# Startup queue order, own values multiplied by VectorE, a tanh gate, and a new order of work in an eight-core Mamba-2, RWKV and expert kernel

## The chip, the cores and the metric

One Trainium2 chip, eight cores, one launch. Every core runs the same program on its own data and none talks to another. The metric is the device time of the slowest core in microseconds (us); runs of the kernel before and of the kernel after stand beside each other. The engines of a core are TensorE (PE in the rows, its weight loads PEld), VectorE (DVE), ScalarE (ACT), GpSimd (POOL) and SyncE (SP), which here only issues transfers.

## The reference

Two sequences (batch b) of T = 1024 tokens, model width D = 128, all float32. Four parts follow one another:

```
h = x;  twice:  h = h + out_proj(rms(ssm(silu(conv4(in_proj(layernorm(h)))))*silu(z)))   # Mamba-2, state 64, 4 heads
s1 = h + x;  x1 = layernorm(s1);  x2 = layernorm(x1 + ternary_down(gelu(ternary_up(rmsnorm(x1)))))
K = (mix of x2 with its neighbour) @ Wk, V, R alike;  e = clip(exp(K + decay terms), e^-20, e^10)
out_t = sigmoid(R_t) * (sum_{s<t} e_s V_s + u_t V_t) / (sum_{s<t} e_s + u_t)             # 1024 channels, RWKV-like
x3 = layernorm(x2 + out @ Wo + bo);  y = layernorm(x3 + sum over top 4 of 16 experts)
```

(The values of V and R come from mixes of neighbouring tokens as those of K do, and both have biases, bv and br.)

## The kernel before, in words

**Tiling.** Four cores share a sequence (NB = 2, NQ = 4). Each computes the two Mamba layers and the feed-forward part for all 1024 tokens of its sequence, and the attention and the experts for its own OWN = 256 tokens only. The two Mamba layers are cut into tiles of TT = 512 tokens, numbered n = 0 to 3 (layer n // 2), each of NC = 4 chunks of Q = 128 tokens, numbered g = 0 to 15. In a tile, `turn_in` transposes the normed input, `affine` (ACT) writes `u`, `project_dt`, `project_x` and `project_z` multiply it by `win`, `leave` (ACT) and three `convolution` steps for each of three parts (DVE) make the convolution, `softplus_in`/`softplus_out` the step sizes `a`, and `silu_*` (ACT) the activations. In a chunk, `steps` (POOL), `differences` (PE) and `between` (ACT) make the decay matrix L; `chunk_front` (PE, then DVE), `masked`, `decayed` and `fade` (POOL) and `chunk_back` (PE, then DVE) the scan; `turn_y`, `take_y`, `project_out` and `residual` the output. `ffn_*`, `gelu`, `hidden_*`, `x2_*` are the feed-forward part, in two tiles.

**Attention.** The past (up to six blocks i of 128 tokens, in halves h of 512 channels) goes through `keys(i, h)` (PE), `key_weights` (ACT, exp), `clip_weights` (DVE) and `gather` (PE), which adds the weighted x2 in three banks. `past` (DVE) multiplies these by Wv, `past_sums` (ACT) adds up over rows, `past_values` (DVE) finishes. The core's own tokens go through eight blocks f of 128 channels. `own_block(f)` and `own_decay(f)` (PE) make K, V and R; `own_now` (ACT, L1248 to L1254) leaves u's exp, `val` (V, scaled, bias added) and `er` (exp of -R); `own_past` (ACT) leaves e; `clip_own` (DVE, L1766) clips; `weigh_values` (POOL, L397) multiplies e and u by `val`; `scan_own` (DVE, L1778) runs the sums over time; `join_own` (POOL, L403) adds the current token; `gate_own` (DVE, L1771) makes 1 + exp(-R); `den_own` (DVE, L1786) multiplies it by the denominator; `own_inverse` (ACT, L1268, L1270) takes Ln and Exp(-1); `out_own` (DVE, L1792) multiplies by the numerator; `att_out(f)` (PE) projects.

**What sets the order.** Each engine runs a list of calls written out by hand, in order; semaphores join them. SP issues all loads from one queue: x (first half), cst, par, win of layer 0, row, x (second half), wout, win of layer 1, the two feed-forward weights, then 16 transfers called `late`, with 5.3 MB of the 7.1 MB. `stay_warm` (L780) is a 128-wide product whose result nobody reads, put in at 56 places of PE's list. ScalarE's function tables are loaded by hand by `tables(name)`. Six memsets of DVE (L1497 to L1501, `blank`) zero rows of bt, ct and btok ahead of everything.

## Time and profile before

| | |
|---|---|
| time, three runs | 209.78, 210.07, 212.76 us; median 210.07 |
| the profiled execution | 209.48 us; span of its slowest core (0) 206.9 us, 2.6 us around it |
| spans of cores 0 to 7 | 206.9, 204.8, 206.7, 205.0, 205.7, 205.3, 206.4, 204.4 us |
| granted TensorE clock of cores 0 to 7 | 0.991, 0.995, 0.989, 0.999, 1.000, 0.996, 0.989, 0.999 |
| busy, share of the span | PE 189.9 us (92%), DVE 163.6 (79%), ACT 123.0 (59%), POOL 101.6 (49%) |
| chain that ended last | PE 53%, DVE 20%, issue 11%, ACT 10%, DMA 3%, POOL 1% |

How to read it: PE is the busiest engine, but a busy PE is not proof that it bounds a stage, since its matmul records overlap (each is longer than the distance to the next) and `stay_warm` counts as busy. The stages are about: start to 24 us; Mamba from 24 to 100 us; feed-forward part mixed in from 100 to 140 us; own blocks and gathers from 144 to 171 us; finish of the attention to 186 us; experts to 207 us.

### The profile page before, as it was taken

Reading aid. Unit: us, or ns where it says so; the run is one execution under the profiler, and the core shown is the slowest. Engines: PE = TensorE matmul, PEld = TensorE weight load, DVE = VectorE, ACT = ScalarE, POOL = GpSimd, SP = SyncE. Lnnn points to the kernel's source line nnn. Section 1 sums busy time; section 2 is a strip of 40 time slices with the busy share of each in tenths; the row PEclk is TensorE's granted clock in tenths of the full one; section 3 lists DMA queues with packets and bytes.
Section 4 is the critical chain, followed back from the end, with each engine's and each line's share of the span. In section 5 each row is a group of like instructions: output and inputs, shape, how many; then the busy total and the mean of one; then the engine's idle time right before and its main releaser. Section 6 shows DMA issues by size and latency. Waiting matters only on the chain.

```text
span 206.9 us, 3827 instructions; the slowest of 8 cores (204.4 to 206.9 us)
## 1 busy us (share of the span) xinstructions
PE 189.9 (92%) x1148; PEld 151.3 (73%) x1148; DVE 163.6 (79%) x449; ACT 123.0 (59%) x306; POOL 101.6 (49%) x130
## 2 busy tenths in 40 slices
PE   7799999999999899999999889999999987787990
PEld 3457797887689678787789657976688786686880
DVE  6289299879899886977957871967689999984983
ACT  2269848862779747996556447534766438824430
POOL 0079649276477787509994036400275973520000
PEclk9999999999999999999999999969999999999999
DMA  5999900000000000000000000000000000000000
GB/s 130 303 313 272 337 26 2 2 3 0 2 3 0 0 0 3 3 0 0 3 0 0 5 0 2 0 0 3 2 0 0 3 0 2 3 0 0 0 0 25
DMA packets 3706, 7.49 MB, mean 36 GB/s; under 512 B 1507, under 2 KB 1763, under 8 KB 3559
## 3 DMA queue, kind: packets, MB, share of 16 engines
q1 hardware_dynamic: 3687, 7.26, 11.5%
q8 instruction: 9, 0.15, 0.3%
q14 instruction: 10, 0.08, 0.1%
HBM read 7.12 MB, written 0.13 MB: 35 GB/s over the span
## 4 chain that ended last, share of the span: by engine, by line
PE 53%; DVE 20%; issue 11%; ACT 10%; DMA 3%; POOL 1%; SPq 1%; DVEq 0%; ACTq 0%
DVE acc L1552 4%; PE p_y L615 4%; PE turn L723 3%; PE p_diff L585 3%; DMA row<-in_row 3%; PE turn L562 3%; PE p_out L637 2%; DVE run L1778 2%; PE p_ds L619 2%; PE p_diff L780 2%; PE p_y L610 2%; PE turn L736 2%; PE p_ds L813 2%; PE turn L680 2%; PE p_y L608 2%
## 5 line engine op out<-in xcount | busy, mean ns | idle before, releaser
L1552 DVE SCALAR_TENSOR_TENSOR acc<-turn,par,acc 128x511 f32<-128x511 f32 (+2 forms) x36 | 25.6, 741 | 2.1 <-ACT acc L1129 1.9
L336 POOL TENSOR_TENSOR mt<-gm,L 128x512 f32<-128x512 f32 x16 | 20.7, 1296 | 12.1 <-ACT decay L1137 6.3
L310 POOL TENSOR_TENSOR st<-a,cst 128x512 f32<-128x512 f32 x16 | 16.5, 1040 | 13.2 <-DVE a L1536 12.5
L397 POOL TENSOR_TENSOR w<-w,val 128x512 f32<-128x512 f32 x8 | 11.1, 1389 | 23.2 <-DVE w L1766 23.2
L1167 ACT ACT_TABLE_LOAD x14 | 18.0, 1283 | 0.2
L585 PE MATMUL p_diff<-st,cst 128*128 128x512 f32 x32 | 16.5, 597 | 0.0
L615 PE MATMUL p_y<-xdt,mt 128*128 128x64 f32 x128 | 16.1, 269 | 0.0
L615 PEld LDWEIGHTS p_y<-xdt,mt 128*128 128x128 f32 x128 | 15.6, 192 | 0.0
L403 POOL TENSOR_TENSOR w<-run,w 128x512 f32<-128x512 f32 x8 | 12.5, 1572 | 5.2 <-DVE run L1778 5.2
L1778 DVE TENSOR_TENSOR_SCAN run<-keep,w 128x514 f32<-128x514 f32 x8 | 13.7, 1727 | 0.0
L345 POOL TENSOR_TENSOR xdec<-xdt,decay 128x256 f32<-128x256 f32 x16 | 10.1, 630 | 7.2 <-ACT L L1142 5.3
L354 POOL TENSOR_TENSOR faded<-state,decay 128x256 f32<-128x256 f32 x14 | 9.0, 645 | 8.7 <-DVE state L1588 8.7
L637 PEld LDWEIGHTS p_out<-wout,yT 128*128 128x128 f32 x64 | 8.9, 191 | 4.5 <-ACT yT L1189 2.9
L562 PE MATMUL turn<-u,win 128*128 128x512 f32 x24 | 11.7, 595 | 0.0
L1142 ACT ACTIVATE L<-p_diff 128x512 f32<-128x512 f32 x16 | 9.4, 589 | 3.0 <-PE p_diff L585 2.0
L723 PE MATMUL turn<-watt,mix_k 128*128 128x512 f32 x18 | 10.2, 650 | 0.8 <-ACT ew L1246 0.8
L736 PE MATMUL turn<-vt,ew 128*128 128x129 f32 x72 | 10.0, 280 | 0.6 <-DVE ew L1726 0.6
L637 PE MATMUL p_out<-wout,yT 128*128 128x128 f32 x64 | 10.1, 280 | 0.5 <-ACT yT L1189 0.5
L619 PE MATMUL p_ds<-xdec,btok 128*128 128x256 f32 x32 | 10.4, 407 | 0.0
L736 PEld LDWEIGHTS turn<-vt,ew 128*128 128x128 f32 x72 | 9.2, 196 | 1.6 <-issue 1.4
L1129 ACT ACTIVATE acc<-turn,par 128x512 f32<-128x512 f32 x12 | 9.3, 771 | 1.4 <-PE turn L562 1.4
L610 PEld LDWEIGHTS p_y<-diag,xs 128*128 128x128 f32 x64 | 9.5, 191 | 0.7
(288 smaller groups left out, 546.3 us busy)
## 6 DMA issues: line engine op xcount, KB each, us to landing
watt<-in_watt SPq DMA_DIRECT2D x1, 1536.0 KB
win<-in_win SPq DMA_DIRECT2D x2, 322.0 KB, 6.3
x<-in_x SPq DMA_DIRECT2D x2, 256.0 KB, 4.3
wvn<-in_wvn SPq DMA_DIRECT2D x1, 512.0 KB
wo<-in_wo SPq DMA_DIRECT2D x1, 512.0 KB
gproj<-in_gproj SPq DMA_DIRECT2D x1, 512.0 KB
uproj<-in_uproj SPq DMA_DIRECT2D x1, 512.0 KB
dproj<-in_dproj SPq DMA_DIRECT2D x1, 512.0 KB
```

The source lines that it names most:

```text
L310: v.tensor_tensor(st[g % 2][:, :, :], a[n % 2][:, c, :].unsqueeze(2).broadcast_to([P, NH, Q]), tri.unsqueeze(1).broadcast_to([P, NH, Q]), ...
L336: v.tensor_tensor(mt[g % 2][:, :, :], gm[g % 2][:, :].unsqueeze(1).broadcast_to([P, NH, Q]), L[g % 2][:, :, :], ALU.mult).then_inc(mt_read ...
L562: mm(turns[XBANK[i]][:, :], win[:, n // NT, lo:lo + P], u[:, :], start=True, stop=True).then_inc(x_full[i], 1)
L585: mm(p_diff[:, :, :], low, st[g % 2][:, :, :], start=True, stop=True).then_inc(diff_full, 1)
L615: last = mm(p_y[:, 0, h, :], mt[b][:, h, :], xdt[b][:, h, :], start=False, stop=True, skip_group_check=True)
L619: mm(p_ds, btok[b][:, :], xdec[b][:, :, :], start=True, stop=True).then_inc(ds_full, 1)
L637: last = mm(p_o, yT[g % 2][:, i, :], wout[:, g // NK, i, :], start=(i == 0), stop=(i == 1))
L723: mm(p_keys[i][h], mix_k[:, k], watt[:, 0, n], start=True, stop=False)
L736: last = mm(m_at(f_), ew[i % 2][:, f_ * P:(f_ + 1) * P], vt[:, i, :], start=(i == 0 and f_ % FPB == 0), stop=(i == NPREV - 1), skip_group_ ...
L1167: act.preload_act_table_set(name + "_and_others")
L1552: v.scalar_tensor_tensor(acc[:, j, late:], turns[XBANK[i]][:, 0:TT - late], par[:, l, w:w + 1], acc[:, j, late:], ALU.mult, ALU.add).then_ ...
L1778: v.tensor_tensor_scan(flat(run[f_]), flat(keep), w4[f_][:, 0:2, :].rearrange("p a t -> p (a t)"), 0.0, ALU.mult, ALU.add)\
```

## The change

Four things, in the words of the code. (1) SP's queue: par and row are issued before cst, and everything from wout on only after `u_ready` reaches 1. (2) The six zero rows are set by GpSimd (`blank_rows`), after its first `diagonal(0)` and ahead of `steps(0)`. (3) Own values: V stays in its PSUM bank, which is now the other half of K's; DVE adds the bias and multiplies, reading the bank; ACT's `val` is gone. The gate is tanh, since sigmoid(R) = (1 + tanh(R/2))/2: ACT's Ln and Exp(-1) work on the denominator alone, DVE's gate multiplies (1 + tanh) into it. (4) All five hand-written lists are reordered. The number of `stay_warm` stays 56.

```diff
@@ SP
             sp.dma_start(x[:, 0:NC, :], d["x"][:, 0:NC, :]).then_inc(s_x0, 16)
+            sp.dma_start(par[:, :, :], d["par"]).then_inc(s_par, 16)
+            sp.dma_start(row[:, :, :, :], d["row"]).then_inc(s_par, 16)
             sp.dma_start(cst[:, :, :], d["cst"]).then_inc(s_cst, 16)
-            sp.dma_start(par[:, :, :], d["par"]).then_inc(s_par, 16)
             sp.dma_start(win[:, 0, :], d["win"][:, 0, :]).then_inc(s_win0, 16)
-            sp.dma_start(row[:, :, :, :], d["row"]).then_inc(s_par, 16)
             sp.dma_start(x[:, NC:, :], d["x"][:, NC:, :]).then_inc(s_x1, 16)
+            sp.wait_ge(u_ready, 1)
             sp.dma_start(wout_in, d["wout"]).then_inc(s_wout, 16)
@@ PE, own_block(f_)
                 at(pe, ev_ready, f_ - 1)
+                at(pe, prods_ready, f_ - 1)
+                mm(own_v[k], watt[:, 1, n], own_mix[:, 1, :], start=True, stop=True)
                 mm(own_k[k], watt[:, 0, n], own_mix[:, 0, :], start=True, stop=True).then_inc(k_full, 1)
 
                 at(pe, er_raw, f_)
-                mm(own_v, watt[:, 1, n], own_mix[:, 1, :], start=True, stop=True)
-                mm(own_r, watt[:, 2, n], own_mix[:, 2, :], start=True, stop=True).then_inc(vr_full, 1)
+                mm(own_r, watt[:, 2, n], own_mix[:, 2, :], start=True, stop=True).then_inc(r_full, 1)
@@ ACT, own_now(f_) and own_inverse(f_)
-                f(val[f_][:, :], own_v, ACT.Identity, scale=EPS_V, bias=apar[:, f_, C_BV:C_BV + 1]).then_inc(val_ready, 1)
-                f(er[f_][:, :], own_r, ACT.Exp, scale=-EPS_R, bias=nbr[:, f_:f_ + 1]).then_inc(er_raw, 1)
+                f(er[f_][:, :], own_r, ACT.Tanh, scale=EPS_R / 2, bias=hbr[:, f_:f_ + 1]).then_inc(er_raw, 1)
...
-                act.wait_ge(den_ready, f_ + 1)
-                f(er[f_][:, :], er[f_][:, :], ACT.Ln).then_inc(lden_ready, 1)
+                act.wait_ge(ab_ready, f_ + 1)
+                act.wait_ge(prev_step, len(m_banks) + 2)
+                e = w4[f_][:, 3, 1:]
+                f(e, e, ACT.Ln, scale=2.0 / EPS_V, bias=twice[:, f_:f_ + 1]).then_inc(lden_ready, 1)
                 act.wait_ge(lden_ready, f_ + 1)
-                f(er[f_][:, :], er[f_][:, :], ACT.Exp, scale=-1.0).then_inc(inv_ready, 1)
+                f(e, e, ACT.Exp, scale=-1.0).then_inc(inv_ready, 1)
@@ DVE (weigh_values was GpSimd's; gate_own and den_own as they were are gone)
+            def weigh_values(f_):
...
+                v.scalar_tensor_tensor(w[:, :, 0, :], own_v[f_ % 2].unsqueeze(1).broadcast_to([P, 2, OWN]), bve[:, f_:f_ + 1], w[:, :, 1, :],
+                                       ALU.add, ALU.mult).then_inc(prods_ready, 1)
...
+            def gate_own(f_):
+
+                dve.wait_ge(inv_ready, f_ + 1)
+                dve.wait_ge(er_raw, f_ + 1)
+                v.scalar_tensor_tensor(w4[f_][:, 3, 1:], er[f_][:, :], 1.0, w4[f_][:, 3, 1:], ALU.add, ALU.mult).then_inc(gate_ready, 1)
```

The parts of the new order that the prediction speaks of, in words. Start, PE: after `project_dt(0)` comes `project_x(0, 0)` at once (before: two stay_warms and part 2); DVE: `stats(1)` stands between `softplus_in(0)` and `softplus_out(0)` (before: after both); ACT: `silu_bc(0)` and `affine(1)` stand ahead of both `silu_z(0, *)`. ACT, later: `high_rows` right after `affine(2)`, `age_rows` between `take_y(14)` and `squares(15)`, where x2 of the first tile is on its way. DVE: `ternary(1)` moves from between `chunk_front(8)` and `chunk_front(9)` to after `ffn_low(0)`. Attention, PE: gathers (0, 0) to (2, 0) ahead of `own_block(0)`, and `own_block(7)`, `own_decay(7)` ahead of the last three gathers (before: `own_block(7)` after all gathers, `own_decay(7)` after four further stay_warms). DVE: scans 0 to 6 with the clips and products ahead of `past`, then product 7, scan 7, `past_values`, then gates and outputs in turn. ACT: `tables("exp")` ahead of `key_weights(3, 0)`, `tables("natural_log_exp")` ahead of `past_sums`, all `own_now` and `own_past` ahead of both; before, the two tables weren't loaded there, and `own_now(7)`, `own_past(7)` stood behind `past_sums`.

## Rows read from the trace of the kernel before

**Rows 1.** Stages, core 0: length, busy us (instructions) per engine, granted clock, DMA share, GB/s.
```profile
24.00:126.00 102.00, 98.82 (x630) 80.42 (x629) 85.73 (x256) 68.39 (x173) 63.59 (x86) 1.00 0.02 9
126.00:144.00 18.00, 17.68 (x109) 14.12 (x107) 11.09 (x32) 8.99 (x20) 3.85 (x4) 0.91 0.00 1
144.00:171.00 27.00, 25.82 (x142) 20.51 (x142) 24.10 (x29) 14.85 (x35) 17.60 (x12) 1.00 0.00 1
171.00:186.00 15.00, 11.63 (x93) 10.88 (x93) 14.56 (x32) 9.80 (x36) 5.79 (x5) 1.00 0.01 2
```

**Rows 2.** Timeline of the start: start us, duration us, engine, line, what [idle before].
```profile
5.61 1.11 DVE L1519 TENSOR_SCALAR xn<-x,mv,rs 128x128 f32<-128x128 f32 x4 [0.67 <-ACT rs L1090]
...
8.41 0.78 ACT L1110 ACTIVATE u<-turn,par 128x512 f32<-128x512 f32 x1 [2.84 <-DMA row<-in_row]
...
9.33 1.02 PE L551 MATMUL turn<-win,u 128*128 128x4 f32 x8 [1.34 <-ACT u L1110]
...
11.69 0.86 DVE L1509 BATCH_NORM_STATS2 bn<-x 128x6 f32<-128x128 f32 x4
...
12.75 6.24 DVE L1552 SCALAR_TENSOR_TENSOR acc<-turn,par,acc 128x511 f32<-128x511 f32 x9
...
21.65 0.38 PE L594 MATMUL p_gt<-ct,bt 128*128 128x128 f32 x2
```

**Rows 3.** Transfers: KB each, median us from issue to landing.
```profile
win<-in_win SPq DMA_DIRECT2D x2, 322.0 KB, 6.3
...
cst<-in_cst SPq DMA_DIRECT2D x1, 256.0 KB, 3.7
...
row<-in_row SPq DMA_DIRECT2D x1, 8.0 KB, 5.8
```

**Rows 4.** Groups by line and shape: count, busy us, mean ns, idle before and its cause.
```profile
L1778 DVE TENSOR_TENSOR_SCAN run<-keep,w 128x514 f32<-128x514 f32 x8 | 13.7, 1727 | 0.0
L1552 DVE SCALAR_TENSOR_TENSOR acc<-turn,par,acc 128x511 f32<-128x511 f32 x12 | 8.9, 741 | 1.9 <-ACT acc L1129 1.9
...
L386 POOL MEMSET keep<- 128x514 f32 x1 | 0.5, 527 | 7.9 <-DVE s L1606 7.9
...
L1167 ACT ACT_TABLE_LOAD x14 | 18.0, 1283 | 0.2
```

**Rows 5.** Timeline of own blocks 0 and 1, VectorE and GpSimd.
```profile
149.24 1.22 DVE L1778 TENSOR_TENSOR_SCAN run<-keep,w 128x514 f32<-128x514 f32 x1
150.38 0.39 DVE L1766 TENSOR_SCALAR w<-w 128x512 f32<-128x512 f32 x1
150.69 1.35 DVE L1771 TENSOR_SCALAR er<-er 128x256 f32<-128x256 f32 x1
...
150.53 1.36 POOL L403 TENSOR_TENSOR w<-run,w 128x512 f32<-128x512 f32 x1 [1.50 <-DVE run L1778]
```

**Rows 6.** Timeline of PE: own block 2, half gathers, keys, own block 4.
```profile
150.02 0.59 PE L749 MATMUL p_y<-own_mix,watt 128*128 128x256 f32 x2
...
151.43 0.61 PE L736 MATMUL turn<-vt,ew 128*128 128x129 f32 x4
151.88 0.61 PE L736 MATMUL p_diff<-vt,ew 128*128 128x129 f32 x4
...
153.76 1.02 PE L723 MATMUL turn<-watt,mix_k 128*128 128x512 f32 x2
...
154.85 0.59 PE L749 MATMUL p_y<-own_mix,watt 128*128 128x256 f32 x2
```

**Rows 7.** Timeline from the last gather to the last output, VectorE and ScalarE.
```profile
170.80 0.56 DVE L1752 TENSOR_TENSOR prod<-turn,wvn 128x384 f32<-128x384 f32 x1 [0.40 <-PE p_diff L736]
...
183.93 1.66 DVE L1792 SCALAR_TENSOR_TENSOR w<-w,prev,er 128x256 f32<-128x256 f32 x4
...
175.84 0.40 ACT L1268 ACTIVATE er<-er 128x256 f32<-128x256 f32 x1
...
176.60 0.40 ACT L1268 ACTIVATE er<-er 128x256 f32<-128x256 f32 x1
```

More of the change, by code:

```diff
@@ L418, in gated_wout, with blank_rows @@
                         .then_inc(prep_ready, 1)
+            def blank_rows():
+                for w in btok:
+                    v.memset(w[:, DS:], 0.0).then_inc(rows_set, 1)
+                pool.wait_ge(rows_set, 2)
+                pool.wait_ge(zeros_set, 4)
+                for w in (*bt, *ct):
+                    v.memset(w[DS:, :], 0.0).then_inc(rows_set, 1)
+                pool.wait_ge(rows_set, 6)
             v.memset(eps[:, :], LN_EPS).then_inc(zeros_set, 1)
@@ L839, in _ @@
             stay_warm(p_out)
+            differences(1)
+            sums(0)
             stay_warm(p_out)
+            differences(2)
             project_z(0, 0)
@@ L954, in _ @@
             turn_y(14)
+            stay_warm(flat4(p_diff), G)
             project_out(14)
@@ L1050, in _ @@
             att_out(3)
-            stay_warm(turns[1])
             att_out(4)
@@ L1340, in _ @@
             rstd(2)
+            squares(4)
             affine(2)
+            high_rows()
+            gated_rstd(4)
             take_y(4)
             between(6)
+            leave(2, 0)
             softplus(2)
-            squares(4)
-            gated_rstd(4)
             leave(2, 2)
-            leave(2, 0)
+            take_y(5)
             squares(5)
+            gated_rstd(5)
+            between(7)
             leave(2, 1)
-            age_rows()
-            between(7)
-            gated_rstd(5)
+            between(8)
+            squares(6)
             decays(2)
-            take_y(5)
-            between(8)
+            gated_rstd(6)
             tables("silu")
@@ L1362, in _ @@
             silu_z(2, 0)
+            squares(7)
             silu_z(2, 1)
+            take_y(7)
             tables("natural_log_exp")
-            squares(6)
-            gated_rstd(6)
             between(9)
-            squares(7)
             gated_rstd(7)
-            take_y(7)
+            rstd(3)
+            between(10)
             squares(8)
-            rstd(3)
-            take_y(8)
-            between(10)
             gated_rstd(8)
             affine(3)
+            take_y(8)
+            leave(3, 0)
             between(11)
             squares(9)
+            leave(3, 1)
+            take_y(9)
+            softplus(3)
             gated_rstd(9)
-            leave(3, 0)
-            high_rows()
-            softplus(3)
-            take_y(9)
+            tables("silu")
             leave(3, 2)
+            silu_z(3, 0)
             squares(10)
-            leave(3, 1)
-            gated_rstd(10)
-            tables("silu")
-            silu_z(3, 0)
             silu_x1(3)
+            silu_bc(3)
             take_y(10)
-            silu_bc(3)
             silu_x0(3)
@@ L1404, in _ @@
             squares(12)
+            take_y(12)
+            between(15)
+            ffn_high(0)
             gated_rstd(12)
-            take_y(12)
             tables("gelu")
-            ffn_high(0)
-            squares(13)
             gelu(0, 0)
@@ L1417, in _ @@
             gated_rstd(13)
-            between(15)
             gated_rstd(14)
-            hidden_root(0)
+            x2_rstd(0)
             take_y(14)
-            x2_rstd(0)
+            age_rows()
             squares(15)
@@ L2001, in _ @@
             residual(5)
+            convolution(2, 0, 1)
             convolution(2, 0, 2)
             chunk_back(7)
+            chunk_front(8)
+            residual(6)
             thresholds(2)
             ternary(0)
-            chunk_front(8)
-            ternary(1)
             chunk_front(9)
-            residual(6)
             chunk_back(8)
-            chunk_front(10)
             residual(7)
@@ L2014, in _ @@
             normed(3)
+            chunk_front(10)
             chunk_back(9)
```

484 lines of the change are left out of this document (233 added, 251 removed).

## The prediction, as put on record before the kernel after had run

> **What bounds the kernel now.** I read the busy times by stage first. From 24 to 126 us PE is busy 98.8 of 102.0 us, from 126 to 144 us 17.7 of 18, from 144 to 171 us 25.8 of 27 [rows 1]: these three stages run at PE's pace, and there an order can win no more than PE's idle time, 3.2 + 0.3 + 1.2 us, except where it also moves a PE job elsewhere. From 171 to 186 us it is the other way round: PE has only 11.6 us of work in 15, stay_warms included, while DVE has 14.6 [rows 1]. That stage is a chain through DVE and ACT. The start is a chain too, and the timeline shows its first wait: the normed input is done at 6.72 us (5.61 + 1.11), but ACT writes u only at 8.41, after 2.84 us in which the last thing it missed was the transfer of row [rows 2]. So I look at four places: start, the PE-bound middle, own blocks, finish.
>
> **Start.** Row's landing took 5.8 us, that of cst 3.7 [rows 3]; row was there at 8.4 [rows 2], so it left SP at 2.6 as the fifth transfer, which puts an issue at about 0.5 us. Row is now third, 1 us earlier, and without the 322 KB of win ahead of it. With par and row landed by 5.5 us, ACT can start u when PE's transposes end, which I put 0.4 us behind the normed input, at 7.1. So u is there at 7.9 and not at 9.2: 1.3 us. What may take from this: cst is now issued about 1 us later, at 2.1, so lands near 5.8; the first of four normed inputs is there at about 5.9 (5.61 and a quarter of 1.11); and win was 6.3 us on its way in the middle of two [rows 3], its nearest bound, so that it lands at 2.6 + 6.3 = 8.9 in the bad case and has to be there at 8.0. Bounds for u: 0.3 to 1.3 us.
> Behind u: `project_dt(0)` takes 1.0 us (9.33) and the convolutions start at 12.75 [rows 2], 3.4 us later. Now part 0 is projected at once and `stats(1)` (four of 0.28, 11.69 to 12.55) isn't in front of them on DVE. With u at 7.9: product 8.05 to 9.1, part 0 to 9.9, `leave` to 10.9, convolutions from 11.0, which is 1.75 us earlier. Nine take 6.24 [rows 2], so they end at 17.2. ACT then does `silu_bc(0)` without `silu_z(0, 0)` ahead of it (about 0.5 us), so `chunk_front(0)` runs at 19.5 instead of 21.65: 2.1 us. The six zero rows cost GpSimd 0.53 us each at most, by a memset of the same width [rows 4], 3.2 us, and as little as nothing if it is faster; they lie between 6 and 10 us, while GpSimd waits for `a` (about 11). Cover gone, they would delay `steps(0)`. The transfers held until u start 4.4 us later (7.9 for about 3.5). Before, a DMA share of 0.02 over 102 us [rows 1] says that some 2 us of them were left at 24 us; so they now end near 31. `decay_rows`, the first to want them all, stands behind seven of sixteen chunks, not before 40 us: covered by 9 us at least, and what is late there stops ACT's `high_rows` and the own blocks' inputs. Wout and the feed-forward weights are the first four of the held ones, issued by 10 us; with 6.3 us [rows 3] they are there near 17, ahead of `magnitudes` at 21. I take **-2.0 us** (bounds -0.8 and -2.3).
>
> **Middle, 24 to 144 us.** No product is added or dropped, `stay_warm` stays at 56. At best all 3.5 us of PE's idle time go [rows 1]. One change points that way: `ternary(1)` no longer stands before `chunk_front(9)` on DVE. Two point the other way. `high_rows` (ACT, 1.0 us) now waits for DVE's `decay_rows` with `take_y(4)`, `between(6)` and `leave(2, 0)` behind it, for whom PE waits. `age_rows`, another 1.0 us of ACT that was hidden, stands in the chain x2, transpose, `x2_leave(0)`; ACT is idle a third of this stage (68.4 of 102 us busy) [rows 1], so I count half of these 2 us as late. I can't follow 120 moved calls, so I take **-0.5 us**, bounds -2.5 and +2.5.
>
> **Own blocks and gathers, 144 to 171 us.** PE: a block with its decay is 1.41 us (150.02 to 151.43), half a gather 0.45 (151.43 to 151.88), so a gather 0.90, a keys 1.09 (153.76 to 154.85) [rows 6]. From own_mix on (144.4) the new list has 8 blocks, 5 keys, 7 gathers: 11.3 + 5.5 + 6.3 = 23.1 us, gathers end 167.5 at best, before 170.8 [rows 7]. One block (1.3) came in, two gathers (1.8) went to the time in which PE waited for own_mix.
> DVE could stop that, since PE's block f now waits for product f-2. DVE loses the eight gates and gains eight products of 512 that read a bank: the convolution step, PSUM and SBUF in, is the nearest, 0.74 alone [rows 4] and 6.24 / 9 = 0.69 in a row [rows 2]; so +5.5. The other side of it: two operations that DVE has slowed. After scan 0 GpSimd runs a join of 1.36 from 150.53; DVE's clip, begun before it, takes 0.39 on twice the elements, the gate begun after it 1.35 [rows 5]. A scan takes 1.22 undisturbed [rows 5], 1.73 on the mean of eight [rows 4], so eight lost 4.1 us. GpSimd now has only the joins, half of its 16 operations, so half of such losses go.
> The Trainium skill ("SBUF — State Buffer", Who interferes with whom) has it that a VectorE instruction with two SBUF inputs, or a two-port mode, contends with GpSimd, and one with at most one SBUF input doesn't. The trace agrees for the gate, 1.35 us beside a join. By this rule the new product, with one input in PSUM, would run at its 0.69 beside a join.
> DVE's sum: it can start clip 0 when two blocks (2.6), a decay (0.1) and ACT's exp (0.4) are through, 147.6. To `clip_weights(5, 1)` it has six clips (0.35), six products (0.68), six scans (1.17) and six key clips (0.4): 2.1 + 4.1 + 7.0 + 2.4 = 15.6, ends 163.2 with no contention; five joins that each hold it up to 1.1 us give 168.7, and a gather behind gives 169.6. Block 7 waiting for product 5 in that case puts PE at 171.5. Between 167.5 and 171.5 I take 169.3, so **-1.5 us** (bounds -3.3 and +0.7).
> The two table loads are 1.28 us each by their row, which shows only 0.2 us of idle time ahead of 14 [rows 4]. The first falls between `values_leave(1)` and the keys that ACT needs next, and ACT is busy only 14.9 of 27 us here [rows 1]; the second after `own_past(7)`, near 166, with ACT's next input, the first product of `past`, at 169. Uncovered, both together would cost 2.6.
> The Trainium skill ("ScalarE: Activation LUTs", What ACT_TABLE_LOAD costs) puts a switch at about 1.28 us of load and 1.38 us of drain, 2.66 in all. No run so far shows such a drain; by it the two would be 5.3 us, the second still inside its gap.
>
> **Finish, 171 to 186 us.** Before: 170.80 to 185.59, 14.8 us [rows 7], with block 7's clip, scan and both gates in it and GpSimd between. Now, from the first product of `past` (0): ACT's sums of 0.29 each from 0.6 to 3.0, then inverses every 0.76 us (175.84, 176.60) [rows 7], the last at 3.1 + 8 x 0.76 = 9.2, then a gate and an output, 0.8: 10.0. DVE: `past` to 1.9, product 7 and scan 7 to 3.8, a join that holds the first gate to 5.1, then sixteen of 0.40: 11.5. The longer is DVE's, 11.5 at most, 10.2 without the join. I take 11.3: **-3.5 us** (bounds -4.6 and -2.5). Experts: the same calls, 0 (bounds 0.3 either way).
>
> **Sum.** -2.0 - 0.5 - 1.5 - 3.5 = -7.5 us. The profiled execution's own time is 209.48, so 202.0. It lies 0.6 below the median of the runs, 210.07, which I leave in the range.
>
> **Rivals.**
> *A, the forecast:* each of the four terms near its value: 200 to 204.5. Chance 0.50.
> *B, more comes loose:* PE's waits in the middle go as well (3.5 us, not 0.5), or the fall of the granted clock to 0.91 from 126 to 144 us [rows 1] is absent; 197.5 to 200. For it: core 0 has that fall. Against: the cores at a mean clock of 0.999 or 1.000 end only 1.2 to 2.5 us earlier. 0.12.
> *C, DVE becomes the bound of the own blocks:* five products more, each join still in the way, blocks wait for f-2. Own blocks +0.7 instead of -1.5, finish as said or 1 less: 203.5 to 206. For it: DVE 24.1 of 27 us busy. Against: half of GpSimd's work there is gone. 0.17.
> *D, the new order gives the start back:* ACT's `high_rows`, `age_rows`, or a list entry whose partner is late by 0.3 to 0.5 us, a few times over 120 us; +2.5 instead of -0.5 and half of the start: 205 to 209. For it: every idle us of PE here counts fully. 0.14.
> *E, slower:* the clock. A mean of 0.91 over 18 us [rows 1] is 3.2 us at the lower level, 1.2 GHz, in a stage in which PE had hardly a gap. The new list keeps PE waiting where blocks depend on DVE. Every us of PE-bound work at half clock costs 0.5; the gain of 7.5 is used up once 15 us more run at the lower level, all of the own blocks; 209.5 to 213. Against: the finish, with PE busy 11.6 of 15 us, is at 1.00 [rows 1]. 0.07.
> That the change doesn't do what it says (row not the last that u waits for) is in the start's bound: with par, xn or cst last, 0.8 us of gain at least is from `stats(1)`.
>
> **How the numbers follow.** Likeliest 202.0. Range 199 to 207: it leaves out half of B (0.06), half of D (0.07) and E (0.07), 0.20. What a measurement of this kernel tells from no change is about 2%, below 205.9 or above 214.3. Faster by over 2%: A, B, most of C (0.14) and 0.01 of D, 0.77. Within 2%: 0.03 of C, 0.13 of D, 0.02 of E, 0.18. Slower: 0.05. For A alone the range is 200 to 204.5.
>
> **What would show each step.** Start: u at 7.9 with ACT no longer waiting for row, convolutions at 11.0, `chunk_front(0)` at 19.5. Middle: distance from `chunk_front(0)` to own_mix, before 144.4 - 21.65 = 122.8, now about 122.3; 125 would mean D. Own blocks: from own_mix to `past` 24.9 instead of 26.3, products at 0.7 us beside joins; products at 1.3 or blocks waiting for products would mean C. Finish: 11.3 instead of 14.8, ACT's inverses without a gap. A granted clock under 0.9 over the own blocks would mean E. The prediction is wrong if the distance in the middle grows by over 3 us, or if `past` starts later after own_mix than before.

## The result and the profile after

| | before | after |
|---|---|---|
| time, four runs each | 209.78 to 212.76, median 210.47 us | 202.19 to 203.25, median 202.39 us |
| profiled execution; span of its slowest core | 209.48; 206.9 (core 0) | 202.42; 200.6 (core 3) |
| spans of cores 0 to 7 | 204.4 to 206.9 | 200.3, 200.1, 199.9, 200.6, 200.3, 200.0, 200.5, 199.7 |

The ratio is 0.961 (95% interval 0.953 to 0.969): faster. 202.0 was predicted, with a range of 199 to 207. Of the 7.1 us between the profiled executions 6.3 lie in the span and 0.8 around it (2.6 us before, 1.8 after). Of the experiments below, 23 of the 53 executions of kernels with VectorE's products are left out, in which at least two cores took about 220 us or more at a granted clock of 0.81 to 0.87 (no execution of the 14 with GpSimd's products or of the 39 of the kernel before beside them did so, and nothing here explains it), and five that came out over 1.5% above the fastest of their kernel, at 206.2 to 209.3 us; of the profiles of after_again and gate_exp the six other cores are read.

Four windows of the kernel after, core 3, which answer to [rows 1]. Columns: window, length, then busy us (instructions) of PE, PEld, DVE, ACT, POOL, granted clock, DMA share, GB/s.

```profile
24.00:126.00 102.00, 99.22 (x625) 79.73 (x623) 85.70 (x255) 68.27 (x173) 68.72 (x91) 1.00 0.07 22
126.00:144.00 18.00, 17.80 (x120) 14.80 (x120) 11.98 (x37) 10.79 (x22) 3.52 (x4) 1.00 0.00 1
144.00:168.50 24.50, 24.36 (x133) 19.65 (x133) 20.00 (x29) 15.05 (x32) 8.33 (x7) 1.00 0.00 1
168.50:179.60 11.10, 9.70 (x82) 9.13 (x82) 10.89 (x28) 8.97 (x32) 2.52 (x2) 1.00 0.01 2
```

The middle looks as before, except that the clock of 0.91 from 126 to 144 us is gone. The own blocks take 24.5 us with PE 99% busy, the finish 11.1 us.

The timeline of the start, to hold against [rows 2], and the landings, which answer to [rows 3]:

```profile
3.76 0.87 DVE L1504 BATCH_NORM_STATS2 bn<-x 128x6 f32<-128x128 f32 x4 [2.36 <-DMA x<-in_x]
5.58 1.11 DVE L1514 TENSOR_SCALAR xn<-x,mv,rs 128x128 f32<-128x128 f32 x4 [0.67 <-ACT rs L1086]
7.15 0.64 PEld L537 LDWEIGHTS turn<-cst,xn 128*128 128x128 f32 x4 [1.78 <-DMA cst<-in_cst]
...
8.12 0.78 ACT L1106 ACTIVATE u<-turn,par 128x512 f32<-128x512 f32 x1 [2.58 <-PE turn L537]
...
11.95 6.64 DVE L1547 SCALAR_TENSOR_TENSOR acc<-turn,par,acc 128x511 f32<-128x511 f32 x9
...
20.73 0.46 PE L589 MATMUL p_gt<-ct,bt 128*128 128x128 f32 x2
```

```profile
cst<-in_cst SPq DMA_DIRECT2D x1, 256.0 KB, 5.0
par<-in_par SPq DMA_DIRECT2D x1, 21.0 KB, 2.6
row<-in_row SPq DMA_DIRECT2D x1, 8.0 KB, 2.9
```

Row no longer holds u up. PE's transposes wait for cst, which was issued at 2.1 and took 5.0 us, so u starts only 0.3 us earlier than at 8.41.

The other cores of the same two profiles give the next table. In it u is the start of ACT's u, cf0 that of `chunk_front(0)`, x2t that of `x2_turn(0)`, ob that of `own_block(0)`, past that of the first product of `past`, outs the end of the last `out_own`. All are read from each core's timeline; us between two landmarks.

| | u | u to cf0 | u to x2t | x2t to ob | ob to past | past to outs | outs to end |
|---|---|---|---|---|---|---|---|
| before, cores 1, 3, 4, 5, 7 | 7.30 to 8.59 | 13.2 | 109.2 | 25.70 | 26.2 to 26.3 | 14.8 | 21.2 |
| before, cores 0, 2, 6 | 8.01 to 8.41 | 13.2 | 109.2 | 26.9 to 27.0 | 26.3 | 14.8 | 21.2 to 21.35 |
| after, all cores | 7.21 to 8.12 | 12.6 | 109.5 | 26.4 | 24.5 | 11.07 | 21.0 |

In these two profiles the cores of one kernel agree from u on within 0.15 us, except where the granted clock falls between 132 and 140 us. Three cores had that before and none after. Core 0 before, windows with the columns as above:

```profile
134.00:136.00 2.00, 2.00 (x13) 2.00 (x14) 1.25 (x7) 1.24 (x5) 0.00 (x0) 0.69 0.00 0
136.00:138.00 2.00, 2.00 (x4) 0.87 (x4) 1.46 (x10) 0.00 (x0) 0.00 (x0) 0.50 0.00 0
```

So a core's time here is the landing of its transfers, plus a fixed chain, plus such falls. The slowest core counts, and without a fall the chain from u to the end became 4.7 us shorter: 109.2 + 25.7 + 26.25 + 14.8 + 21.2 = 197.1 against 109.5 + 26.4 + 24.5 + 11.07 + 21.0 = 192.5.

VectorE and GpSimd in the own blocks, to hold against [rows 5]:

```profile
148.94 1.23 DVE L1779 TENSOR_TENSOR_SCAN run<-keep,w 128x514 f32<-128x514 f32 x1
150.09 0.40 DVE L1763 TENSOR_SCALAR w<-w 128x512 f32<-128x512 f32 x1
150.25 1.37 POOL L395 TENSOR_TENSOR w<-run,w 128x512 f32<-128x512 f32 x1 [19.05 <-DVE run L1779]
150.52 0.75 DVE L1771 SCALAR_TENSOR_TENSOR w<-p_out,bve,w 128x512 f32<-128x512 f32 x1
151.19 0.71 DVE L1722 TENSOR_SCALAR ew<-ew 128x512 f32<-128x512 f32 x1
```

The new order puts the product where the join runs, and the product takes 0.75 us there. Groups of the kernel after by line and shape, to hold against [rows 4] (count, busy us, mean ns, idle before):

```profile
L1779 DVE TENSOR_TENSOR_SCAN run<-keep,w 128x514 f32<-128x514 f32 x8 | 10.3, 1288 | 0.2
...
L1722 DVE TENSOR_SCALAR ew<-ew 128x512 f32<-128x512 f32 x7 | 3.7, 552 | 0.6 <-ACT ew L1242 0.6
...
L1763 DVE TENSOR_SCALAR w<-w 128x512 f32<-128x512 f32 x8 | 3.2, 404 | 3.5 <-ACT w L1253 3.5
L1771 DVE SCALAR_TENSOR_TENSOR w<-p_y,bve,w 128x512 f32<-128x512 f32 x4 | 3.0, 751 | 0.1
```

The scans fell from 1.73 to 1.29 us. The finish, ACT and then DVE:

```profile
171.47 0.49 ACT L1265 ACTIVATE w<-w,twice 128x256 f32<-128x256 f32 x1
171.99 0.42 ACT L1267 ACTIVATE w<-w 128x256 f32<-128x256 f32 x1
172.31 0.49 ACT L1265 ACTIVATE w<-w,twice 128x256 f32<-128x256 f32 x1
...
177.92 0.42 ACT L1267 ACTIVATE w<-w 128x256 f32<-128x256 f32 x1
```

```profile
172.44 1.80 DVE L1786 SCALAR_TENSOR_TENSOR w<-er,w 128x256 f32<-128x256 f32 x2
...
178.37 0.43 DVE L1786 SCALAR_TENSOR_TENSOR w<-er,w 128x256 f32<-128x256 f32 x1
178.71 0.88 DVE L1792 SCALAR_TENSOR_TENSOR w<-w,prev 128x256 f32<-128x256 f32 x2
```

ACT's eight inverses run without a gap every 0.85 us, and DVE's last gate starts when the last of them ends.

### The profile page after: what moved, and what is told of

Its sections match the earlier page's. It is cut to its first block, busy times and chain, and to the rows that moved or that the text cites. A ratio compares the mean times of both kernels' runs of the same rounds, so it can differ in the third digit from the quotient of the medians.

```text
span 200.6 us, 3832 instructions; the slowest of 8 cores (199.7 to 200.6 us)
## 1 busy us (share of the span) xinstructions
PE 188.5 (94%) x1148; PEld 150.7 (75%) x1148; DVE 155.7 (78%) x445; ACT 124.4 (62%) x300; POOL 92.8 (46%) x128
## 3 DMA queue, kind: packets, MB, share of 16 engines
q1 hardware_dynamic: 3687, 7.26, 12.6%
## 4 chain that ended last, share of the span: by engine, by line
PE 52%; DVE 14%; issue 12%; POOL 8%; ACT 8%; DMA 2%; SPq 1%; DVEq 0%; POOLq 0%; ACTq 0%
PE p_diff L580 5%; PE p_y L610 4%; PE turn L718 3%; PE turn L573 3%; PE turn L557 3%; DMA cst<-in_cst 2%; PE p_out L632 2%; DVE w L1771 2%; PE p_ds L614 2%; PE turn L731 2%; ACT w L1265 2%; DVE acc L1547 2%; PE p_ds L809 2%; PE p_gt L675 2%; POOL X L369 2%
## 5 line engine op out<-in xcount | busy, mean ns | idle before, releaser
L1547 DVE SCALAR_TENSOR_TENSOR acc<-turn,par,acc 128x511 f32<-128x511 f32 (+2 forms) x36 | 26.4, 743 | 2.0 <-ACT acc L1125 1.3
L395 POOL TENSOR_TENSOR w<-run,w 128x512 f32<-128x512 f32 x8 | 10.8, 1356 | 31.6 <-DVE run L1779 31.6
L1163 ACT ACT_TABLE_LOAD x16 | 20.5, 1283 | 0.3
L557 PE MATMUL turn<-u,win 128*128 128x512 f32 x24 | 12.1, 600 | 0.0
L1779 DVE TENSOR_TENSOR_SCAN run<-keep,w 128x514 f32<-128x514 f32 x8 | 10.3, 1288 | 0.2
L718 PE MATMUL turn<-watt,mix_k 128*128 128x512 f32 x18 | 9.4, 602 | 0.6 <-ACT ew L1242 0.6
L605 PE MATMUL p_y<-diag,xs 128*128 128x128 f32 x64 | 9.7, 274 | 0.0
```

Of the source, the lines that this page charges most:

```text
L557: mm(turns[XBANK[i]][:, :], win[:, n // NT, lo:lo + P], u[:, :], start=True, stop=True).then_inc(x_full[i], 1)
L605: mm(p_y[:, 0, 2 * i:2 * i + 2, :], xs[k][:, i, q], diag[:, n // NT, i, :], start=first(g) and i == 0, stop=False, skip_group_check=True)
L718: mm(p_keys[i][h], mix_k[:, k], watt[:, 0, n], start=True, stop=False)
L1163: act.preload_act_table_set(name + "_and_others")
L1547: v.scalar_tensor_tensor(acc[:, j, late:], turns[XBANK[i]][:, 0:TT - late], par[:, l, w:w + 1], acc[:, j, late:], ALU.mult, ALU.add).then_ ...
```

## The experiments

One theory and two rivals stood at the outset. The theory: what the start gains runs through to the end, and the attention gains by taking GpSimd out of VectorE's way. The rivals: the middle gives the start back; or PE alone bounds the own blocks, so that the place of the products is worth little there. The series ran on three chips, on which the kernel before had medians of 212.6 (queue_before, cst_second, no_hold, middle_before), 212.07 (after_again, start_before, values_gpsimd, gate_exp) and 210.0 us (the last four of the table). The kernel after itself wasn't run on the first and the third, so times are held against the kernel before on the same chip, and distances in the timelines against the first profile of after. Where the table has one time and no ratio, it is that of one execution.

| kernel | times | ratio to before (95% interval) |
|---|---|---|
| queue_before | 204.84 to 207.63 (4) | 0.971 (0.964 to 0.977) |
| cst_second | 202.29, 203.78 | 0.957 (0.950 to 0.964) |
| no_hold | 203.02 to 204.35 (5) | 0.959 (0.954 to 0.963) |
| middle_before | 202.49 to 203.17 (3) | 0.956 (0.949 to 0.962) |
| after_again | 203.54 | |
| start_before | 203.07, 203.34 | 0.960 (0.953 to 0.966) |
| values_gpsimd | 211.89 to 212.16 (4) | 1.001 (0.997 to 1.006) |
| gate_exp | 207.74 | |
| values_gpsimd_later | 209.04 to 210.07 (10) | 1.001 (0.999 to 1.004) |
| joins_doubled | 212.9 | |
| r_doubled | 205.28 | |
| cst_second_lean | 203.04 to 206.04 (5) | 0.974 (0.969 to 0.980) |

### The queue: queue_before, no_hold, cst_second

```diff
 x[first half]
+cst
 par
-row
-cst
 win of layer 0
+row
 x[second half]
-wait_ge(u_ready, 1)
```

That is queue_before. no_hold drops only the last line of these, cst_second moves only cst, to the second place.

> SP's queue as in the kernel before (cst second, row fifth, no hold until u), all else as after. Theory 1 (the queue is worth what the start shows): u waits for row again, so ACT starts u near 8.4 instead of 8.12, and the end comes 0.2 to 0.9 us later: 202.6 to 203.3. Theory 2 (whatever the start gains is given back before x2 of the first tile is transposed, which stands at 117.60 in both kernels): x2_turn(0) stays within 0.3 us of 117.6 and the total within 0.3 us of after. A miss of both would be a faster kernel, by cst landing 1 us earlier and GpSimd's diagonal with it.

> The new queue order, but without SP's wait for u, so the bulk transfers start at about 3.5 us. Theory 1 (the hold matters, the bulk shares the DMA engines with cst, win and par): cst and row land 0.5 to 2 us later, u starts at 8.5 or later, total 0.3 to 1.0 us higher. Rival (the small transfers are ahead in the queue and keep their place): landings within 0.3 us of after, total the same within 0.3 us.

> cst issued second, before par and row; x, cst, par, row, win, second x, then the hold. In after, PE's transposes waited for cst until 7.1 us. Theory 1 (cst is what u waits for now): transposes start near 6.3 when all four normed inputs are there, u starts at 7.3 to 7.7 instead of 8.12, convolutions 0.4 to 0.8 us earlier than 11.95, chunk_front(0) 0.3 to 0.8 earlier than 20.73; total 0.3 to 0.8 lower if the middle keeps it. Rival (row or par becomes the last): u not before 8.0, no change in the total. Theory 2 (the middle gives starts back): u earlier, x2_turn(0) still at 117.6, total within 0.3 us.

The cores' timelines tell what each order does. The distance from the first bn (x has landed) to u was 3.41 to 5.36 us in queue_before, 3.42 to 4.36 in after, 3.41 to 4.55 in no_hold, 3.47 to 3.83 in cst_second. Where row is fifth it is what u waits for in all cores but one. Where cst is fourth it is cst in the slowest core and three more of after; in the other four something else comes last, PE's own `warm_up`, whose products hold its transposes. Core 1 of after shows it: GpSimd, which waits for cst too, starts its diagonals at 5.29, but PE's transposes start at 6.73, right behind the last of those products.

```profile
4.17 2.77 PE L527 MATMUL p_diff<-acc 128*128 128x512 f32 x3
5.29 1.25 POOL L402 TENSOR_SCALAR diag<-cst,par 128x128 f32<-128x128 f32 x2 [4.36 <-DMA cst<-in_cst]
6.73 0.77 PE L537 MATMUL turn<-cst,xn 128*128 128x128 f32 x4
```

With cst second neither row nor cst holds u, which was theory 1 for cst_second; its gain in u is 0.2 us on the mean of the cores and 0.5 on the worst, and a shorter `warm_up` was not tried. The hold until u is worth little: without it cst landed at 7.1 us on the mean of the cores (6.2 and 6.8 in the two profiles of after) and win of layer 0 at 8.6 (7.6 and 7.9), in core 4 late enough for the convolutions to begin 4.5 us behind u, and no_hold's time can't be told from cst_second's. Wherever the convolutions began 3.8 us behind u, u to x2t stayed within 109.3 to 109.55 us, whatever u was (but for core 4 of queue_before, whose clock fell later in the start: 110.75): core 2 of no_hold had u at 7.00 and x2t at 116.31, core 6 of cst_second 9.28 and 118.76. So theory 2, that a start is given back, is wrong for the time of u.

queue_before lost more than the 0.2 to 0.9 us expected, 2.5 to 3.2 against the mean times of its neighbours on the same chip. Part of that is x itself, which landed anywhere between 3.4 and 6.7 us there. The kernel before has the same queue and had x by 3.85 us in all eight cores, and with another queue, in cst_second_lean, x came as late as 6.35 us; so whether the queue has a share in it, no run shows. Part is three falls of the clock (cores 0, 5 and 7). Another part was new: in cores 3, 5 and 7 the convolutions began 4.6 to 5.0 us behind u instead of 3.8, with PE at a granted clock of 0.50 to 0.62 from 9 to 11 us. The clearest case is core 5 of cst_second_lean, windows with the columns as above:

```profile
5.00:7.00 2.00, 1.94 (x3) 0.34 (x1) 0.65 (x4) 0.00 (x0) 0.00 (x0) 1.00 0.78 263
7.00:9.00 2.00, 0.30 (x2) 0.14 (x2) 1.33 (x10) 0.50 (x2) 1.45 (x5) 1.00 0.21 79
9.00:11.00 2.00, 1.80 (x12) 1.59 (x13) 0.58 (x2) 0.78 (x1) 1.97 (x4) 0.90 0.00 0
11.00:13.00 2.00, 2.00 (x11) 2.00 (x11) 0.00 (x0) 0.00 (x0) 0.00 (x0) 0.50 0.00 0
13.00:15.00 2.00, 2.00 (x4) 0.97 (x5) 1.65 (x12) 0.66 (x5) 0.10 (x1) 0.50 0.68 225
```

x landed at 6.35 us, PE was idle for most of 7 to 9 us, and from 11 to 17 us it ran at 0.50, its level of 1.2 GHz. u came at 10.06 and the convolutions at 15.75, u to x2t was 112.2 us instead of 109.5, and this core set the time, 207.21 us. Not every late x does this: in core 6 of cst_second it landed at 5.59 us, the clock stayed at 1.00, and nothing was lost behind u.

### The lists: middle_before, start_before, after_again

middle_before takes PE's, DVE's, ACT's and GpSimd's calls between `chunk_front(0)` and `x2_turn(0)` in the order of before; start_before those of PE, ACT and DVE up to `chunk_front(0)`.

```diff
 DVE, start_before
 softplus_in(0)
-stats(1)
 softplus_out(0)
-convolution(0, 0, 0)
-convolution(0, 0, 1)
+stats(1)
 convolution(0, 2, 0)
 ...
 PE, middle_before, ahead of x2_turn(0)
-stay_warm(flat4(p_diff), G)
-stay_warm(flat4(p_diff), G)
```

> The lists of PE, DVE, ACT and GpSimd from chunk_front(0) on are those of the kernel before up to the point where x2 of the first tile is transposed (x2_turn(0)); start, queue, attention and functions as after. Theory 1 (the new order of the middle is what gave the 0.9 us of the start back): x2_turn(0) 0.5 to 0.9 us earlier than 117.60, total 0.4 to 0.9 lower than after. Theory 2 (an order can't win here, the start's gain is lost in either order): x2_turn(0) at 117.6 within 0.3, total within 0.4. Rival (the new order did win something against a start of another shape): total 0.5 to 2 us higher. Between cf(0) and x2_turn(0) it has two stay_warms fewer than after, 0.44 us, and two more behind it.

> The lists of PE, ACT and DVE up to chunk_front(0) are those of the kernel before, with part 2 of the projection first, silu_z(0, 0) ahead of silu_bc(0) and stats(1) behind softplus_out(0); queue, GpSimd's list and all that follows as after. Theory 1 (the new start order wins 0.6 us up to chunk_front(0), but what the next chunks need comes no sooner): u to chunk_front(0) 13.2 us instead of 12.6, yet u to x2_turn(0) stays 109.5 within 0.2, and the total within 0.3 of after. Theory 2 (it is worth what it shows at chunk_front(0)): u to x2_turn(0) 110.1, total 0.6 higher.

> The kernel after, unchanged, on the chip of this series. Theory (each core's time is the landing of its own x, plus a fixed chain from there, plus 1.6 us where the granted clock falls between 134 and 138 us): from u to the end the cores agree within 0.2 us as in the first profile (u to the last output 171.4 us), u minus the first bn is between 3.4 and 4.4 us, depending on cst's landing. Total 202.2 to 203.5. Rival (something differs by core further back): distances from u that vary by over 0.5 us without a fall of the clock.

| | u to convolutions | u to cf0 | u to x2t | x2t to ob |
|---|---|---|---|---|
| before | 4.3 | 13.2 | 109.2 | 25.7 |
| after, after_again | 3.8 | 12.6 | 109.5 | 26.4 |
| start_before | 4.3 | 12.9 | 109.7 | 26.4 |
| middle_before | 3.8 | 12.6 | 109.35 | 26.6 |
| cst_second_lean | 3.8 | 12.6 | 109.5 | 26.4 |

middle_before has the new start and the old middle. It reaches cf0 0.6 us sooner behind u than before, and x2t 0.15 us later: the chunks behind cf0 don't take the head start up. Against after it wins 0.15 us at x2t and nothing at ob (135.95 behind u, after 135.9), its two stay_warms having moved behind x2t. That is theory 2: x2t moved by less than its 0.3 us, and the total didn't change. Theory 1, 0.5 to 0.9 us to be had there, is wrong. In start_before the old lists cost 0.3 us at cf0, where theory 1 had 0.6, and 0.2 at x2t. So of the start's order 0.2 us last, beside the new middle, and theory 1 holds in its main point only. after_again repeats the first profile: u to outs was 171.46 to 171.57 us in five cores (171.47 in the first), and 173.11 in core 2, whose clock fell. Such falls cost 1.6 us with the new lists and 1.3 with the old one. In the profiles with the new lists they came in 0 of 8 cores (after, start_before, middle_before, r_doubled, both kernels with GpSimd's products), 1 of 8 (no_hold, joins_doubled, cst_second_lean) and 3 of 8 (cst_second, queue_before), and in 1 and 2 of the six cores that are read of after_again and gate_exp.

### Own values and the clash with GpSimd: values_gpsimd, values_gpsimd_later, joins_doubled

```diff
 ACT own_now
+f(val[f_][:, :], own_v[f_ % 2], ACT.Identity, bias=bve[:, f_:f_ + 1]).then_inc(val_ready, 1)
 GpSimd weigh_values (DVE's is gone)
+v.tensor_tensor(w[:, :, 0, :], w[:, :, 1, :], val[f_]..., ALU.mult).then_inc(prods_ready, 1)
```

> The products of own values go back to GpSimd (ACT leaves val first), in the new order, and all else as after. GpSimd gets 8 products of about 1.4 us beside its 8 joins, DVE loses 8 of 0.75, ACT gains 8 of about 0.4. Theory 1 (PE bounds the own blocks, DVE has room): scans go from 1.29 back towards 1.7 us and the clips from 0.40 to 0.57, own_block(0) to past stays 24.5 within 0.3; the loss shows in the finish, where product and join of block 7 come late: 11.07 becomes 11.5 to 12.5; total 0.5 to 1.5 us higher. Rival (taking GpSimd out of DVE's way is what made the own blocks shorter): own_block(0) to past 25.5 or more, finish too, total 1.5 to 3 higher. Other rival: nothing changes, within 0.3.

This is a full miss: no faster than before, ob to past 31.9 us instead of 24.5, a loss of some 9 us where the theories had 0.5 to 3 (7.4 of it in this stage, the rest mostly behind outs, where 21.0 us became 21.0 to 23.1). GpSimd's product and join follow each other while DVE waits; core 0:

```profile
149.28 1.23 DVE L1789 TENSOR_TENSOR_SCAN run<-keep,w 128x514 f32<-128x514 f32 x1 [1.30 <-POOL w L397]
...
150.90 1.29 POOL L397 TENSOR_TENSOR w<-w,val 128x512 f32<-128x512 f32 x1 [1.66 <-DVE w L1782]
152.16 1.26 POOL L403 TENSOR_TENSOR w<-run,w 128x512 f32<-128x512 f32 x1
152.23 2.28 DVE L1789 TENSOR_TENSOR_SCAN run<-keep,w 128x514 f32<-128x514 f32 x1 [1.07 <-POOL w L397]
```

In this order each scan stands right behind its product. DVE waits 7.5 us for GpSimd (6.2 of it before 170 us), the key clips behind it come late, and PE waits 4.2 us for one of these. So the order was put right in a second kernel:

```diff
 DVE
 clip_own(0)
-scan_own(0)
 clip_own(1)
+scan_own(0)
 clip_weights(3, 0)
-scan_own(1)
 clip_own(2)
-scan_own(2)
+scan_own(1)
```

> As values_gpsimd, but in DVE's list each scan stands one block later, behind the next block's clip, so that GpSimd's product has time; scans 6 and 7 stand behind past. In values_gpsimd DVE stood 6.2 us before its scans, waiting for GpSimd, and PE's gathers behind it. Theory 1 (most of the loss was an order that fits DVE's own products and not GpSimd's): own_block(0) to past 25 to 27 us instead of 31.9, total 204 to 208. Rival (the products on GpSimd cost this much whatever the order): 29 us or more, total 210 or more. If it came within 0.5 us of after, the place of the products would be worth nothing.

ob to past is 27.4 us in six of the cores, past to outs 13.3 to 13.8, together 41.2, as before (26.3 + 14.8 = 41.1); the time is that of before (1.001, 0.999 to 1.004). Theory 1 was right that the order counts (27.4 against 31.9), but 27.4 and the total, 209.8, both lie above its ranges. With GpSimd's products the scans take 1.61 us and the clips 0.90; core 1, from 143 to 188 us:

```profile
L1789 DVE TENSOR_TENSOR_SCAN run<-keep,w 128x514 f32<-128x514 f32 x8 | 12.8, 1606 | 0.0
L1782 DVE TENSOR_SCALAR w<-w 128x512 f32<-128x512 f32 x8 | 7.1, 894 | 5.4 <-ACT w L1272 5.4
L1741 DVE TENSOR_SCALAR ew<-ew 128x512 f32<-128x512 f32 x7 | 6.7, 990 | 0.0
```

These three groups (scans, clips, key clips) are 26.6 us against 17.2 in after, more than the 6.0 us of products that DVE is rid of. The tanh gate and block 7 ahead of the gathers are both in this kernel, and bring nothing without the move of the products. ACT's `val` is back in it too, which no run separates.

joins_doubled adds load to GpSimd and nothing else, in one execution:

```diff
 join_own
+v.tensor_tensor(spare[:, :, :], run[f_][:, :, 0:OWN], keep[:, :, 0:OWN], ALU.add).then_inc(spare_set, 1)
```

> After each join GpSimd does a second sum of the same shape into a spare tile that nothing reads, about 1.3 us each; all else as after. Theory 1 (GpSimd slows VectorE's operations with two SBUF inputs and its clips, not the product with one input in PSUM): products stay 0.75 us, scans go from 1.29 to 1.5 or more on the mean, gates and outputs in the finish up; own_block(0) to past stays 24.5 within 0.3 since PE bounds it; finish 11.1 to 12. Rival (a join costs only the operation that it overlaps first, or nothing): scans within 0.05 of 1.29 and the finish within 0.2.

Groups of joins_doubled from 143 to 188 us, core 3:

```profile
L1781 DVE TENSOR_TENSOR_SCAN run<-keep,w 128x514 f32<-128x514 f32 x8 | 11.4, 1419 | 0.2
L1765 DVE TENSOR_SCALAR w<-w 128x512 f32<-128x512 f32 x8 | 6.3, 790 | 3.5 <-ACT w L1255 3.5
L1724 DVE TENSOR_SCALAR ew<-ew 128x512 f32<-128x512 f32 x7 | 5.4, 796 | 1.2 <-ACT ew L1244 1.2
...
L1773 DVE SCALAR_TENSOR_TENSOR w<-p_y,bve,w 128x512 f32<-128x512 f32 x4 | 3.0, 750 | 0.1
```

and a piece of its timeline:

```profile
154.35 2.19 POOL L397 TENSOR_TENSOR spare<-run,keep 128x512 f32<-128x512 f32 x1
155.39 1.42 DVE L1765 TENSOR_SCALAR w<-w 128x512 f32<-128x512 f32 x1
```

The product stays at 0.75 us, as theory 1 said. The clips double (0.40 to 0.79), the key clips go from 0.55 to 0.80, the scans from 1.29 to 1.42: 8 x 0.39 + 7 x 0.25 + 8 x 0.13 = 5.9 us more on DVE. ob to past became 31.0 us, 6.5 more (30.8 in most cores), where theory 1 had said nothing more; the scans stayed under its 1.5, and the finish, 12.5, came out over its 12. PE waits for products 4.1 us in all here, and the waits of the kernel after list none in this stage. So sums that nobody reads, on an engine with time to spare, cost this kernel 8 to 10 us. The Trainium skill ("SBUF — State Buffer", Who interferes with whom) has it that VectorE and GpSimd exclude one another where VectorE has two SBUF inputs or runs a copy, a cast or a tensor_scalar in a two-port mode, and not for one SBUF input outside such modes. The doubled clips, the scan of 2.28 us beside GpSimd and the product that doesn't change all agree with that.

### Which engine bounds: r_doubled and gate_exp

```diff
 PE own_block
+mm(own_r, watt[:, 2, n], own_mix[:, 2, :], start=True, stop=True)
 mm(own_r, watt[:, 2, n], own_mix[:, 2, :], start=True, stop=True).then_inc(r_full, 1)
```

> PE makes each R twice (the second product overwrites the first with the same numbers), 2 matmuls more in each of 8 blocks, about 0.44 us each time. Theory 1 (PE bounds the own blocks in the kernel after): own_block(0) to past 24.5 + 3.0 to 3.5, and DVE, which waits more, stays as it is. Rival (DVE or a chain over ACT bounds them, PE's busy share of 99% is only a pipeline that looks full): 1.5 us or less.

The timeline of PE in r_doubled, core 3, has R's two pieces at 150.47 and again at 150.90, so 0.43 us of work in each of 8 blocks, 3.4 in all:

```profile
150.47 0.59 PE L749 MATMUL p_gt<-own_mix,watt 128*128 128x256 f32 x2
150.90 0.59 PE L750 MATMUL p_gt<-own_mix,watt 128*128 128x256 f32 x2
```

ob to past is 27.25 us, 2.7 more. Four fifths come through, a little under the 3.0 to 3.5 expected: PE bounds, and DVE is close behind it. Windows of core 3 of the kernel after again, the stage in two pieces:

```profile
144.00:148.00 4.00, 4.00 (x18) 3.11 (x18) 0.54 (x2) 3.09 (x7) 0.00 (x0) 1.00 0.01 2
148.00:168.50 20.50, 20.36 (x117) 16.53 (x116) 19.46 (x28) 11.96 (x25) 8.33 (x7) 1.00 0.00 1
```

From 148 us on DVE is busy 19.5 of 20.5 us. Its 4.5 us of idle time over the stage lie mostly ahead of block 0's exp, where they are of no use. That is why joins_doubled went through in full (5.9 us more work, 6.5 more time).

```diff
 ACT
-f(er[f_][:, :], own_r, ACT.Tanh, scale=EPS_R / 2, bias=hbr[:, f_:f_ + 1])
+f(er[f_][:, :], own_r, ACT.Exp, scale=-EPS_R, bias=hbr[:, f_:f_ + 1])
-tables("exp")
 DVE, in words
+gate_own(f): er = min(er, BIG) + 1, ahead of each scan
+den_own(f): er = (w + prev) * er, ahead of the inverses
```

> The gate is exp(-R) again: DVE's clamp and 1 + exp(-R) (8 operations on 128 x 256) lie in the own blocks, its den_own (8 of about 0.4 us) ahead of ACT's inverses, whose Ln has no tensor for its bias; tables(exp) is gone; order, values and block 7 ahead of the last gathers stay as after. Theory 1 (the finish got short through block 7's place in the order, and ACT's inverses set its pace): inverses every 0.76 instead of 0.85 us give back 0.7, the first den costs 0.4 to 1.0: past to the last output 10.7 to 11.6 (after 11.07), own_block(0) to past 24.5 within 0.3, total within 0.6 of after. Rival (the tanh gate carries the finish, 8 operations of DVE less on its chain): 13 us or more, total 2 us higher or more.

In the six cores that are read ob to past is 25.7 us, 1.15 more, where theory 1 had nothing more, since eight more operations (3.1 us) meet the full DVE. past to outs is 12.1 to 12.2 instead of 11.07, between what theory 1 and the rival said; the inverses come every 0.76 us again, but the first starts 5.5 us behind past (174.59) and not 2.9 (171.47). Ahead of it on DVE stand the scan and the dens, the first of them beside the last join (core 0):

```profile
173.03 3.11 DVE L1791 SCALAR_TENSOR_TENSOR er<-w,prev,er 128x256 f32<-128x256 f32 x5
```

outs to the end grew from 21.0 to 22.5 us as well: PE waited 2.8 us for the first output (1.2 in after), and its granted clock fell in the finish (0.86 from 169.1 to 181.2 us). With that the whole is 3 to 4 us longer than after, which the rival had right in its sum and theory 1 had not. By these two kernels own blocks and finish, 41.1 us before, are 37.8 with DVE's products and the old gate, and 35.6 with both.

### A try at a better version: cst_second_lean

```diff
 SP
+cst second in the queue
 PE, between chunk_front(15) and x2_turn(0)
-stay_warm(flat4(p_diff), G)
-stay_warm(flat4(p_diff), G)
```

> A try at a better version: cst second in the queue, and the first two of the three stay_warms between chunk_front(15) and x2_turn(0) left out. In cst_second the first bn to u took 3.5 to 3.8 us in all cores (after: 3.4 to 4.4). Theory 1 (both are worth what they show): u at most 3.85 us behind the first bn, u to x2_turn(0) 109.1 instead of 109.5, total 0.4 to 0.8 us below the kernel after. Rival (without the two stay_warms PE's gaps make the clock fall more often, or PE only waits instead): distance to x2_turn(0) unchanged, or more cores with 1.6 us more between x2_turn(0) and own_block(0).

u came 3.41 to 3.80 us behind the first bn in all cores, as expected. Leaving out two stay_warms won nothing, where theory 1 had 0.4 us: u to x2t is 109.5. PE only waits longer there, 0.5 us for GpSimd's masked matrix (0.4 in after) and 0.3 for x2 (none in after), as the rival had it. The times, 203.04 to 206.04, aren't better than after's. No kernel here beats after by more than the intervals; cst_second's queue is sound by its timelines but not proved by its time.

## Why the prediction was right or wrong

**Start, -2.0 us: too much.** At cf0 0.9 us were there, and at x2t nothing: it stands at 117.60 us in the slowest core of both kernels, since u comes 0.3 sooner and u to x2t takes 0.3 more. The step that failed is that cst, issued 1 us later, "lands near 5.8": it took 5.0 us where it had taken 3.7, and landed at 7.1. The prediction has u begin at 7.1 and done at 7.9; it began at 8.12 and was done at 8.90. From there its steps held: the convolutions 3.05 us behind the end of u (3.1 predicted), so at 11.95 and not 11.0. The nine of them took 6.64 us and not 6.24, and cf0 came at 20.73 and not 19.5. And the prediction took a gain at cf0 for one at the end. The zero rows did cost nothing, but moving them brought the slowest core 0.1 us at most: before, DVE was busy with them until it began its statistics, at 3.85 us in every core; after, it waits for x until 3.3 to 4.2 (3.76 in the slowest core), and cst or `warm_up` comes later anyway.

**Middle, -0.5 us: wrong in sign, and two causes half cancelled.** From cf0 to ob the slowest core took 0.4 us more (122.88 to 123.28). Without falls of the clock it is 1.6 more (121.64 in core 1 to 123.28): 0.9 up to x2t, where the head start isn't taken up, and 0.7 behind it, where the two gathers and the keys that came ahead of the own blocks only partly fill PE's waits. The prediction booked those gathers as free. Against it stand 1.2 us because no core's clock fell, which is rival B's second half. The falls come and go between executions of one list, but they are rarer with the new ones. A mean granted clock of 0.992 or less, as the three fallen cores of before have, was there in 185 of the 312 cores of the 39 later executions of before, in none of 32 cores of after and in 10 of 48 of after_again, those near 220 us not counted. So much of that gain is likely the change's; why, no run shows. What rival D named, `high_rows` and `age_rows`, isn't what did it: with the old order up to x2t 0.15 us came back there, and nothing at ob.

**Own blocks, -1.5 us: -1.75 measured.** Product 0.75 us beside a join (0.68 to 0.69 predicted), scans 1.29 (between the 1.17 and 1.73 of the working), 24.5 us and not 24.9. Half of the scans' loss was to go, and nearly all went: 3.5 of the 4.1 us. The prediction left open whether PE or DVE sets the pace; both nearly do, PE by a little. Rival C did not come, but joins_doubled shows how near it was. The mechanism, that halving GpSimd's work sets DVE free, is shown by values_gpsimd_later, in which with GpSimd's products, in an order that suits them, all of the gain is gone, and by joins_doubled, in which more work for GpSimd alone slows DVE. But part of the 1.75 us was moved and not won: two gathers and a keys went ahead of own_block(0), 2.9 us of PE by the working, for which x2t to ob pays 0.7. Both table loads were hidden, as predicted: 1.28 us at 143.13 between `values_leave(1)` and key weights at 144.42, and 1.28 at 165.90, with ACT's next input at 169.1. The Trainium skill ("ScalarE: Activation LUTs", What ACT_TABLE_LOAD costs) adds 1.38 us of drain to a load; here the load began 0.01 us behind the operation before it, and the key weights 0.01 us behind the load's end, so this trace shows none.

**Finish, -3.5 us: -3.7 measured.** The size was right by luck, as its bound was the wrong engine. It had DVE as the longer side with sixteen operations of 0.40, 11.3 us, and ACT's side at 10.0. The pace is ACT's: an inverse takes 0.85 and not 0.76 us, since its Ln with a tensor as bias takes 0.49 instead of 0.40, and the last ends 9.8 us behind `past` (9.2 predicted); a gate and two outputs behind it take 1.25 (0.8 predicted). That makes 11.07. The held first gate was there: two gates in 1.80 us beside the last join.

**Experts, 0: -0.3.** The sum in the span is -0.9 + 0.4 - 1.75 - 3.7 - 0.3 = -6.3, with 0.8 outside it, against -7.5. Two misses, 1.1 us at the start and 0.9 in the middle, were made good by 0.8 outside the span, which no step had named, and by 0.25 + 0.2 + 0.3 in the other stages. So that the total came within 0.4 us is luck in good part. The time outside the span was 1.8 to 3.1 us in the 39 later executions of before (means of 2.0 to 2.35 by chip) and 1.7 to 1.9 in all of the other kernels, so 0.2 to 0.5 us of the 0.8 recur; what makes them, no run shows. Had the slowest core's clock fallen as in three cores before, the time would have been near 204.0.
